# An attention and feed-forward layer on eight cores: batch statistics, casting transfers, units spread over the heads, and a resident output projection

**Profiler page.** The page is one execution under the profiler, slowest core; times in us unless marked ns, Lnnn a source line. Parts: engine busy times, 40 slices in busy tenths (PEclk is TensorE's granted clock), DMA queues, the critical chain, the costliest instruction groups (busy, mean ns, idle before and its releaser), DMA issues.

```text
span 3484.0 us, 41609 instructions; the slowest of 8 cores (3461.7 to 3484.0 us)
## 1 busy us (share of the span) xinstructions
PE 2922.0 (84%) x14816; PEld 1382.1 (40%) x14816; DVE 1569.7 (45%) x2486; ACT 903.4 (26%) x1503; POOL 179.0 (5%) x252
## 2 busy tenths in 40 slices
PE   1569999989988177776999999999997699849885
PEld 1234544545544133332444444444443244324332
DVE  4534344444344446566555555555564111122332
ACT  1223333333333112223232332323323100030000
POOL 0000000000000000000000000000000000000000
PEclk9789999999999688887999999999999799979997
DMA  6213112121100623331111111111112332246655
GB/s 220 85 37 105 34 58 82 55 85 43 48 25 21 212 97 121 107 105 61 49 43 43 43 43 49 43 43 43 43 40 60 123 113 91 75 158 231 222 200 192
DMA packets 64888, 309.11 MB, mean 89 GB/s; under 512 B 8752, under 2 KB 20400, under 8 KB 40112
## 3 DMA queue, kind: packets, MB, share of 16 engines
q1 hardware_dynamic: 29808, 160.16, 13.6%
q0 software_dynamic: 23936, 115.36, 10.2%
q10 hardware_dynamic: 10944, 30.94, 2.7%
HBM read 224.64 MB, written 81.79 MB: 88 GB/s over the span
## 4 chain that ended last, share of the span: by engine, by line
PE 66%; DVE 12%; DMA 12%; issue 5%; ACT 4%; DVEq 0%; ACTq 0%; SPq 0%; POOL 0%; POOLq 0%
PE ps L1074 30%; PE ps L974 13%; PE ps L1127 10%; PE ps L982 7%; DMA ys<-AT 5%; DMA CF<-ys 2%; DMA WDS<-wdT 2%; DVE STT L447 2%; PE ps L1035 2%; DMA CF<-woutT 1%; PE ps L1024 1%; ACT SM L820 1%; DVE PT L536 1%; DVE SM L561 1%; ACT PR L788 1%
## 5 line engine op out<-in xcount | busy, mean ns | idle before, releaser
L1074 PE MATMUL ps<-AT,WS 128*128 128x512 bf16 x2816 | 643.1, 382 | 14.0 <-DVE FX L633 8.4
L1127 PE MATMUL ps<-BB,AT 128*128 128x512 bf16 x2048 | 468.2, 391 | 135.7 <-DVE SM L691 55.0
L1074 PE MATMUL ps<-HD,WS 128*128 128x512 bf16 x2112 | 485.5, 380 | 0.0
L974 PE MATMUL ps<-AT,WQK 128*128 128x512 bf16 x2048 | 477.9, 389 | 0.0
L1074 PEld LDWEIGHTS ps<-AT,WS 128*128 128x128 bf16 x2816 | 276.6, 98 | 351.6 <-issue 23.8
L1127 PEld LDWEIGHTS ps<-BB,AT 128*128 128x128 bf16 x2048 | 204.6, 100 | 396.2 <-issue 169.9
L1060 PE MATMUL ps<-BB,SM 128*128 128x512 bf16 x1024 | 255.2, 416 | 104.1 <-DVE BB L544 65.0
L514 DVE TENSOR_REDUCE STT<-ps 128x1 f32<-128x640 f32 (+4 forms) x256 | 178.2, 735 | 332.7 <-PE ps L1009 204.2
L1074 PEld LDWEIGHTS ps<-HD,WS 128*128 128x128 bf16 x2112 | 206.9, 98 | 250.2 <-issue 1.7
L974 PEld LDWEIGHTS ps<-AT,WQK 128*128 128x128 bf16 x2048 | 198.8, 100 | 229.3 <-issue 22.2
L982 PE MATMUL ps<-WV,AT 128*128 128x512 bf16 x1024 | 234.5, 386 | 0.0
(11 more groups left out here) (104 smaller groups left out, 2779.8 us busy)
## 6 DMA issues: line engine op xcount, KB each, us to landing
CF<-wl SPq DMA_DIRECT2D x48, 1024.0 KB, 8.0
AT<-zTs SPq DMA_DIRECT2D x32, 1408.0 KB, 10.1
WR<-wgu SPq DMA_DIRECT2D x44, 512.0 KB, 3.7
zTs<-ZB POOLq DMA_DIRECT2D x88, 256.0 KB, 3.5
XS<-x POOLq DMA_DIRECT2D x16, 1024.0 KB, 5.2
CF<-woutT SPq DMA_DIRECT2D x16, 1024.0 KB, 6.6
CF<-x POOLq DMA_DIRECT2D x16, 1024.0 KB, 8.1
x1s<-SM POOLq DMA_DIRECT2D x16, 1024.0 KB, 5.0
```

What stands on the lines that cost most here:

```text
L974: ins = e.matmul(o, w[:, k * P:(k + 1) * P], h1T(k, q * 512, 512), start=(k == 0), stop=(k == NKE - 1))
L1074: ins = e.matmul(bank(u, b), wset(n, w, k), moving(p, m, k), start=(k == 0 and m not in "547"), stop=(k == 7), skip_group_check=True)
L1127: ins = e.matmul(ps0[:, (st % 2) * 1024 + n * 512:(st % 2) * 1024 + (n + 1) * 512], AT[:, lo:lo + P], wd_ap(kt)[:, n * 512:(n + 1) * 512], ...
```

**Timings so far.**

| what | value |
|---|---|
| median of 3 runs | 3490.71 us (3486.13 to 3491.6) |
| the profiled execution's own span, slowest core (core 1) | 3484.0 us |
| spans of the eight cores | 3461.7 to 3484.0 us |
| PE (matmul) busy | 2922.0 us, 84% |
| VectorE (DVE) busy | 1569.7 us, 45% |
| ScalarE (ACT) busy | 903.4 us, 26% |
| HBM read, written | 224.64 MB, 81.79 MB |
| chain that ended last | PE 66%, DVE 12%, DMA 12% |

**Computes.**

```python
def reference(x, w_qkv, w_out, wq_gate, s_gate, wq_up, s_up, wq_down, s_down):
    # x: (8, 2048, 2048) float32, one sequence per core
    x = x + layernorm(attn(layernorm(x), w_qkv, w_out))
    x = x + layernorm(ffn(layernorm(x), wq_gate, s_gate, wq_up, s_up, wq_down, s_down))
    return x
# attn: q, k, v = x @ w_qkv.T, 16 heads of 128; sliding window of 512 in chunks of 512
#       (a query sees the 512 keys before it), softmax; then @ w_out.T
# ffn:  W = (wq - 128) * scale per row; down(silu(gate(x)) * up(x)), hidden size 5632
# layernorm: (x - mean) / sqrt(var + 1e-5), without weights
```

**Patch.** The first stage takes mean and variance with `bn_stats` and `bn_aggr`, two blocks in flight, and each block's V unit follows its successor's transposes; x comes through the four slots of CF. The weights of Q, K, V and of the output projection come by transfers that write bf16 where they are used (`wl_d` and `woutT_d` are float32 in DRAM), with no cast on an engine. The units of all heads are put in one list with the chunk that needs each, and a quota per chunk spreads them up to the last head. The output weights lie in CF, WV and V before the heads are over. The output projection works in six PSUM banks; VectorE reads the statistics from PSUM and adds x to the scaled product there, without the mean, which the second norm removes and the last step adds back (`nmx`). The first products of the feed-forward part are interleaved with the end of the projection. SBUF places change throughout.

```diff
 def lead_steps():
     out = []
     for st in range(NST):
         out.append(("lnt", st))
-        if st % 4 == 3:
-            out += [("v", 0, v) for v in range(st - 3, st + 1)]
-            out += [("qk", 0, kind, st // 4) for kind in range(2)]
+        if st > 0:
+            out.append(("v", 0, st - 1))
+        if st >= 5 and st % 4 in (1, 2):
+            out.append(("qk", 0, st % 4 - 1, st // 4 - 1))
+    return out + [("v", 0, NST - 1), ("qk", 0, 0, 3), ("qk", 0, 1, 3)]
+def unit_quota(due):
...
     return out
 def head_steps():
...
+    todo = [(4 * h + q, ("qk", h, kind, q)) for h in range(1, NH) for q in range(4) for kind in range(2)]
+    todo += [(16 * g + v // 4 + 2, ("v", g, v)) for g in range(1, 4) for v in range(NST)]
+    todo.sort(key=lambda x: x[0])
+    quota, total = unit_quota([d for d, _ in todo]), len(todo)
+    out = []
+    for ci in range(NCI):
+        h, c = divmod(ci, NCH)
+        free = [x for x in todo if x[1][0] == "qk" and x[0] <= ci + 4
+                or x[1][0] == "v" and ci >= 16 * x[1][1] - 14]
+        mine = [x[1] for x in free[:sum(quota[:ci + 1]) - total + len(todo)]]
+        todo = [x for x in todo if x[1] not in mine]
+        n = len(mine)
+        cut = [n // 3, 2 * n // 3 if n > 1 else n]
+        out += [("sc", h, c, 0), ("sc", h, c, 1)]
+        if ci >= 2:
+            out.append(("pv", ci - 2))
+        out += mine[:cut[0]]
+        if ci >= 1:
+            out.append(("nm", ci - 1))
+        out += [("sc", h, c, 2), ("sc", h, c, 3)]
+        out += mine[cut[0]:cut[1]]
+        if ci >= 1:
+            out += [("tp", ci - 1, g) for g in range(min(2, NGRP[(ci - 1) % 4]))]
+        out += mine[cut[1]:]
+        if ci >= 1 and NGRP[(ci - 1) % 4] > 2:
+            out.append(("tp", ci - 1, 2))
+    assert not todo
+    ci = NCI - 1
+    return out + [("pv", ci - 1), ("nm", ci), ("out0",)] + [("tp", ci, g) for g in range(NGRP[ci % 4])] + [("pv", ci)]
 LEAD = lead_steps()
 HEADS = head_steps()
...
-LOADS += [_s[1:] for _s in HEADS if _s[0] == "cast"]
-LOAD = {x: i for i, x in enumerate(LOADS)}
...
+def freed_by(x):
+    if x[0] == "v":
+        return UN[("v", x[1] - 1, NST - 1)]
+    return UN[("qk", x[1] - 2, "qk".index(x[0]), 3)]
+LOADS += sorted([("v", g, q) for g in range(1, 4) for q in range(4)]
+                + [(kind, h) for h in range(2, NH) for kind in "qk"], key=freed_by)
...
+        def wout(k):
+            if k < 8:
+                return CFb[:, k * 2048:(k + 1) * 2048]
+            if k < 12:
+                return WV[:, (k - 8) * 2048:(k - 7) * 2048]
+            return V[:, (k - 12) * 2048:(k - 11) * 2048]
...
+        def obank(r):
+            b = (len(UN) + 1) % 2
+            src, i = [(ps1, b), (ps1, 1 - b), (ps0, 2), (ps0, 3), (ps0, 0), (ps0, 1)][r % 6]
+            return src[:, i * 512:(i + 1) * 512]
...
+            for st in range(NST):
...
+                if st >= 4:
+                    e.wait_ge(a_hn, st - 3)
+                e.dma_start(CFs(st % 4), x0_d[rows(st), :]).then_inc(x_ld[st % 4], 16)
...
+        def sync_x0(e, st):
+            if st < 2:
+                e.wait_ge(un_mm, UN[("qk", 14 + st, 0, 3)])
+                e.wait_ge(un_mm, UN[("qk", 14 + st, 1, 3)])
+            else:
+                e.wait_ge(x1_w[st % 2], 16 * (st // 2))
+                e.wait_ge(h2n, st - 1)
+            e.dma_start(XO[st % 2][:], x0_d[rows(st), :]).then_inc(xo_ld[st % 2], 16)
+        def sync_attn(e, st):
+            i = 4 * (NH - 1) + st // 4
+            e.wait_ge(at_w[i % 2], 16 * (i // 2 + 1))
+            if st < 2:
+                e.wait_ge(sc_mm, 16 * (NH - 1))
+            elif st == 2:
+                e.wait_ge(sc_mm, 16 * NH)
+            else:
+                e.wait_ge(h2_mm, st - 2)
+            e.dma_start(AH[st % 3][:], atT_d[st].rearrange("p h c -> p (h c)")
+                        ).then_inc(at_ld[st % 3], 16)
...
         def pool_program(e):
+            e.dma_start(IDB[:], ident_d).then_inc(c_id, 16)
+            for i, x in enumerate(LOADS):
+                if i >= 8:
+                    e.wait_ge(un_mm, freed_by(x))
+                if x[0] == "v":
+                    e.dma_start(WV[:, x[2] * 2048:(x[2] + 1) * 2048], wl_d[i]).then_inc(wv_ld[x[2]], 16)
+                else:
+                    s = qk_slot(x)
+                    e.dma_start(WQK[:, s * 2048:(s + 1) * 2048], wl_d[i]).then_inc(wqk_ld[s], 16)
+                if i == 7:
+                    e.dma_start(MK[:, 0:P], maskq_d[0:P, 0:P]).then_inc(c_mk, 16)
+                    e.dma_start(MK[:, P:2 * P], maskq_d[0:P, C:C + P]).then_inc(c_mk, 16)
+                    e.wait_ge(a_hn, NST)
+                    for k in range(8):
+                        e.dma_start(wout(k), woutT_d[rows(k), :]).then_inc(wo_ld[k], 16)
+            e.wait_ge(un_mm, UN[("v", 3, NST - 1)])
+            for k in range(8, 12):
+                e.dma_start(wout(k), woutT_d[rows(k), :]).then_inc(wo_ld[k], 16)
+            e.wait_ge(un_mm, UN[("pv", 47)])
+            for k in range(12, 16):
+                e.dma_start(wout(k), woutT_d[rows(k), :]).then_inc(wo_ld[k], 16)
             for st in range(NST):
...
+                e.wait_ge(x1p, 4 * st + 4)
+                e.dma_start(x1_d[rows(st), :], XO[st % 2][:]).then_inc(x1_w[st % 2], 16)
...
+        def dve_aggr(e, c, b, va):
             e.wait_ge(dvc, nd)
...
+            e.bn_aggr(c["mv"], bns[b]).then_inc(va, 1)
...
+            dve_x_stats(e, 0)
             for st in range(NST):
...
+                if st + 1 < NST:
+                    dve_x_stats(e, st + 1)
+                c = LN[f"a{st % 2}"]
                 dve_shift(e, c, a_rs, st + 1)
                 if st >= 2:
                     e.wait_ge(lt_mm, 2 * (st - 1))
-                e.tensor_scalar(HN[sl], xs, c["rs"], c["nm"],
+                e.tensor_scalar(HN[st % 2], CFs(st % 4), c["rs"], c["nm"],
                                 ALU.mult, ALU.add).then_inc(a_hn, 1)
...
+        def dve_x_stats(e, st):
+            e.wait_ge(x_ld[st % 4], 16 * (st // 4 + 1))
+            for n in range(4):
+                tick(e.bn_stats(bns[st % 2][:, 6 * n:6 * n + 6],
+                                CFs(st % 4)[:, n * 512:(n + 1) * 512]))
+            dve_aggr(e, LN[f"a{st % 2}"], st % 2, a_va)
...
         def dve_out(e):
-            e.wait_ge(un_mm, len(UN))
-            for k in range(NKE):
-                e.wait_ge(wo_ld[k % 2], 16 * (k // 2 + 1))
-                e.tensor_copy(BBpg(k), CFs(2 + k % 2)).then_inc(wo_cast, 1)
             for st in range(NST):
...
+                dve_y(e, st)
+                if st == NST - 1:
+                    dve_step(e, 0, 0)
+                dve_x1_stats(e, st)
+                if st == NST - 1:
+                    dve_step(e, 0, 1)
+                dve_h2(e, st)
+                if 9 <= st < 14:
+                    dve_hsum(e, 0, st - 9)
+                if st == 14:
+                    for i in range(5):
+                        dve_wsum(e, 0, i)
...
+        def dve_y(e, st):
+            c, x = LN["y"], XO[st % 2]
+            for n in range(4):
+                e.wait_ge(proj_mm, 4 * st + n + 1)
+                tick(e.bn_stats(bns[0][:, 6 * n:6 * n + 6], obank(4 * st + n)))
+            dve_aggr(e, c, 0, y_va)
+            e.wait_ge(y_rs, st + 1)
+            e.wait_ge(xo_ld[st % 2], 16 * (st // 2 + 1))
+            for n in range(4):
+                e.scalar_tensor_tensor(x[:, n * 512:(n + 1) * 512], obank(4 * st + n), c["rs"],
+                                       x[:, n * 512:(n + 1) * 512], ALU.mult, ALU.add
+                                       ).then_inc(x1p, 1)
+            tick(e.scalar_tensor_tensor(nmx[st], c["mv"][:, 0:1], -1.0, c["rs"],
+                                        ALU.mult, ALU.mult))
+        def dve_x1_stats(e, st):
+            for n in range(4):
+                e.wait_ge(x1p, 4 * st + n + 1)
+                tick(e.bn_stats(bns[1][:, 6 * n:6 * n + 6], XO[st % 2][:, n * 512:(n + 1) * 512]))
+            dve_aggr(e, LN["h"], 1, h_va)
+        def dve_h2(e, st):
+            c = LN["h"]
+            dve_shift(e, c, h_rs, st + 1)
+            e.tensor_scalar(AH[st % 3][:], XO[st % 2][:], c["rs"], c["nm"],
+                            ALU.mult, ALU.add).then_inc(h2n, 1)
...
         def act_out(e):
-            act_at_load(e, 0)
-            act_at_load(e, 1)
             for st in range(NST):
...
                 act_rstd(e, LN["y"], y_va, y_lv, y_rs, st + 1)
+                if st == NST - 1:
+                    act_first(e, 0)
                 act_rstd(e, LN["h"], h_va, h_lv, h_rs, st + 1)
-            e.wait_ge(proj_mm, 4 * NST)
-            e.wait_ge(x1_rdy, NST)
-            act_wset(e, 0)
-            act_h2(e, NST - 1)
+                if st == NST - 2:
+                    act_wset(e, 0)
+                if st < NST - 1:
+                    act_h2(e, st)
...
+            for st in range(NST):
+                for n in range(4):
+                    if st > 0 and n == 3:
```

(250 more changed lines are left out.)

391 lines of the change are left out of this document (108 added, 283 removed).

**Estimate beforehand.** The prediction took PE to bound the kernel only where it is fed, and three stages to starve it. Its terms, 100 + 45 + 65 + 140 - 10 = 340 us off 3490.7, gave 3150 us, range 3100 to 3225 us.

**Effect.** The edit saved 10.8% of the run time.

The kernel now takes 3117.8 us, the median of four runs (3117.5 to 3118.4), against 3491.2 us beside it (four runs, 3486.1 to 3532.9); the ratio is 0.8916 with a 95% interval of 0.8854 to 0.8977. The forecast was 3150 us, in a range of 3100 to 3225 us. The profiled execution's span fell from 3484.0 to 3116.3 us, by 367.7 us.

A forecast was written before the change was run, and what follows sets the result against it.

The forecast's parts named there:

- small loss: Start of the feed-forward part: some 10 us are lost where its sums are interleaved.
- Output projection: Output projection, 396.8 us: full clock and VectorE under 10 us per row block against PE's 15 give about 257, 140 less.
- First stage: Start until 254 us: first V unit near 40 us, then PE's own 110 us; ends near 150 us, 100 us earlier.
- since VectorE passes each block twice for its sums: First stage: reason given for PE being busy only 110.4 of 177 us; batch statistics would about halve the passes.
- Heads: Heads, up to about 1155 us: PE is busy 825 of 901 us; about 45 us to be saved.
- Units spread to the last head and no casts: Heads: the means claimed to save about 45 us.
- Output weights: Before the output projection: PE's 65.0 us wait for the last cast goes entirely with resident weights.
- feared slow transfers: 64 casting transfers on one queue, each 7 us late with PE waiting: about 3540 us; given little, slower 0.02.

**Why the prediction was right in size, and where its reasons fell short.**

The prediction said 340 us off, in four gains and a small loss; the trace shows 367.7 us. What moved the time is that PE, the engine that bounds this kernel, is fed where it starved: 127.3 us in the output projection with the feed-forward part behind it, 119.5 us before the first scores, 67.9 us in the heads, 55.3 us in the wait for the output weights.

**Output projection (forecast 130 us: 140 in the projection, less 10 at the start of the feed-forward part; measured 127.3 us): size right, reason half of it.** The prediction compared VectorE's work per row block, under 10 us, with PE's 15 us. Both are right: VectorE is busy 9.7 us per block. The chain of the changed kernel in this stage is PE's alone, one block in 14.9 us (start, length, what):

```profile
1085.42 1.05 PE ps L1143 x16
1086.47 13.81 PE ps L1131 x64
1100.28 1.04 PE ps L1143 x16
1101.33 13.81 PE ps L1131 x64
1115.14 1.04 PE ps L1143 x16
```

Two edits are needed for that. With VectorE's statistics doubled, so that it is busy 14.5 us in a block (13.4 us in the old kernel), the kernel takes 61.0 us more. With its work left short but four PSUM banks in place of six it takes 55.3 us more: PE must then wait at every block for its own last bank's statistics, norm and sum. The prediction named only the first. Comparing busy times tells the pace only if neither engine ever waits for the other's latest piece, and the two spare banks, 6.9 us of PE's work against a chain of 3 us, are what makes that so. The old block of 22.3 us was itself a chain: transposes, ScalarE's copies of the four banks, then all of VectorE's passes. What the copies were worth by themselves no run shows.

**First stage (forecast 100 us; by the same cut, at 254 and 142 us, 112 us, and 119.5 us to the first score): size nearly right, but the cause given, "since VectorE passes each block twice for its sums", is one of several.** In the changed kernel the two passes put back alone cost only 10.4 us. The old order put back alone, four blocks of transposes and then 22.8 us of units in a lump, costs 34.0 us, and the prediction didn't name it. VectorE then stands while PE works off the lump, because ScalarE, which makes the last step of each block's statistics, first copies the lump's units (in the old kernel's first stage VectorE waited 74.8 us for that step); then PE stands for the next blocks. The interleaved order gives PE 3.45 us of V unit per block, and half a Q or K unit on average, while VectorE prepares the next.

These two are not the whole. The changed kernel with the old order still reaches its first score at 168.0 us, 84.1 us ahead of the old kernel (252.1 us), though both have that order. The two traces show where. Some 35 us lie at the start: the first V unit begins at 42.3 us there and at 77.1 us in the old kernel, where VectorE first cast eight sets of weights, waiting for their transfers, and began its first sum at 43.2 us. (With the new order as well it begins at 29.9 us.) Nearly all of the other 49 us lie in the turns of four blocks and their units: 51 us each in the old kernel, 33 to 37 us there. In the old kernel a block took VectorE 7.7 us, since the two passes, ScalarE's step and the scaling ran one after the other, one block at a time; with batch statistics and two blocks in flight it is 4.3 us. So under the old order VectorE's passes were on the path after every lump, though VectorE was busy only 75.4 of 177 us. An estimate from these rows: 4.5 us of passes in place of 2.5 us of batch statistics, in each of the 13 blocks whose sums PE waited for, make some 26 us, more than the 10.4 us that the passes cost under the new order. How much of the 84.1 us is due to the passes, to the second block in flight and to the casts no run separates.

A part is the clock. In the 20 us from 160 us on, with PE busy 6.6 us, the granted clock of the old kernel was 0.50, the level of 1.2 GHz; from 77 to 254 us it was 0.78, and the first stage's transposes had a median of 311 ns. After the change it is 1.00, the level of 2.4 GHz, and the median is 219 ns. The Trainium skill, "TensorE: Matmul & The Clock Gate", in "Part 1: The HAM clock gate", says that the array is throttled by default and that activity releases it; the two levels here agree.

**Heads (forecast 45 us, measured 67.9 us): the step "Units spread to the last head and no casts" failed in both its cause and its size.** With the old distribution of the units alone put back the kernel took 3115.5 us, no more than 3117.8 us: the matmuls are the same, and a unit put into the last head is missing in an earlier one. With the old order inside a chunk put back as well it took 62.8 us more, 57.8 us of it in the heads. So the main cause is an edit that the prediction didn't mention: the third group of a chunk's transposes no longer follows the first two directly, and the product with V comes a chunk later. Which of these two moves gave more was not tried. PE's waits for the copy of a transposed group before the next transposes went from 24.7 us (48 times) to 1.4 us, those for exponents from 47 to 18 us; all its waits in the heads together went from some 77 to 35 us. Some 16 us are clock: the Q and K matmuls of the heads kept PE busy 234 ns each on average before (449.6 us for 1920) and 226 ns after (426.7 us for 1888). For the 40 casts of 1.2 us that left VectorE, and everything else, 10 us of the 67.9 remain; the casts were not put back by themselves.

**Output weights (forecast 65 us, measured 55.3 us): mechanism right.** The sum left out that behind the removed wait stands another: the last heads' attention must be written to DRAM and read back, 9.7 us. In the old kernel it lay under the weights' wait.

**The feared slow transfers did not hold up PE for weights.** As the strongest way to a slower end the prediction named that each of the 64 casting transfers comes 7 us late, and put that at about 3540 us; 64 times 7 us is 448 us, which would make about 3600 us. They cost PE a single wait of 1.1 us for weights. They did share the start with the blocks of x: the first of these landed in 6.5 us, the fourth in 25.5 us, VectorE waited 27.1 us for x in nine waits, and PE began its first transposes at 22.3 us, the largest wait left in the first stage. The Trainium skill, "DMA: Bandwidth & Descriptors", in "SWDGE vs HWDGE vs iDMA", says that only transfers issued by GpSimd can cast. The trace agrees: all 64 are issued there, while x is issued by SyncE.

So the total came close in part by cancellation: 23 us too little for the heads and 12 to 20 us for the first stage stand against 10 us too much for the weights. In the heads the reason given would have led to the wrong edit: the spread could be left out.

**What to carry to other kernels.**

Where PE idles, follow the chain of waits before making an engine's operations shorter, and look at the order of the work and at how far each engine may run ahead. In the heads the order inside a chunk was worth 58 us and everything else 10 us. In the first stage, with the other edits in place, order was worth 34 us and the shorter statistics 10 us. A low busy share does not clear an engine: VectorE, busy 43% of the old first stage, was on the path after every lump and stood behind ScalarE during it. And what an edit is worth depends on the others, so figures from undoing one at a time need not add up to the whole. When results are consumed from PSUM through a norm, keep as many banks beyond one block as PE fills during the chain from the last bank's statistics to its first release (here 3 us of chain and two banks of 3.45 us each; one spare bank was not tried). Spreading filler work evenly only helps if PE has idle slots that the filler really fits and none opens where it was taken from.

**What the runs showed of the hardware.**

The batch statistic of 512 float32 columns took 0.68 us from SBUF and 0.69 us from PSUM, so the place made no difference, and four of them (2.5 us in the chain) gave both moments of a row for little more than one pass of 2048 columns for one moment (2.28 us). A casting transfer of 1 MB float32 into 0.5 MB bf16 landed in 5.3 us at the median (Q and K weights), but in about 22 us for the first V weights, beside the first blocks of x.
